# A slice-attention block after a GNN layer: paired heads, fp16 slice logits and a re-ordered slice loop

## What was changed

The slice logits take the row and the folded weights as fp16 high and low halves: three fp16 products in place of one fp32 product, and the row is turned as two fp16 halves. To have the halves ready, ScalarE and GpSimd make them one tile earlier, in another order, and TensorE turns the next tile at the end of a pass. In the chain between the loops, W_q W_k^T is formed once during the slice loop, and heads are taken in pairs on 128 partitions through block-diagonal operands; v is multiplied by W_out before the attention is applied, the softmax's division moves to the copies that leave PSUM, and copies are split between ScalarE and VectorE by halves. GpSimd clears the block operands before the slice loop. The diff, cut to its core:

```diff
-    wxs_dram = nc.dram_tensor("wxs_scratch", (P, KC, HG), F32, kind="Internal").ap()
+    wxs_dram = nc.dram_tensor("wxs_scratch", (P, 2, KC, HG), F16, kind="Internal").ap()
...
+            for cleared in (bfx4, wv_two, g_two, g_blocks, v_blocks, a_blocks):
+                pool.memset(cleared, 0.0).then_inc(mid_clear, 1)
...
             def halves(q, j):
-                if not isinstance(q, int) or q < T:
-                    row_lows(q, j)
-                if not isinstance(q, int) or q >= 2:
+                if not isinstance(q, int) or 2 <= q <= T + 1:
                     weight_lows(q - 2, (j - 2) % R)
+                if not isinstance(q, int) or q + 1 < T:
+                    row_lows(q + 1, (j + 1) % R)
                 if not isinstance(q, int) or 1 <= q <= T:
                     quotient(q - 1, (j - 1) % R)
 
+            row_lows(0, 0)
...
             def turn_f(t, j):
-                pe.wait_ge(f_xn_ready, t + 1)
+                pe.wait_ge(xl_ready, t + 1)
                 if not (isinstance(t, int) and t == 0):
                     pe.wait_ge(f_xT_ready, t)
-                for kc in range(KC):
-                    last = pe.transpose(ps[:, 5, kc * TN:(kc + 1) * TN], f_xn[:, j, kc * P:(kc + 1) * P], ident[0:TN, 0:TN])
+                for half, x_half in enumerate((f_xh, f_xl)):
+                    for kc in range(KC):
+                        last = pe.transpose(xt16[:, half * KC + kc, 0:TN], x_half[:, j, kc * P:(kc + 1) * P], ident16[0:TN, 0:TN])
                 last.then_inc(f_xt_done, 1)
 
             def logits(t, j):
...
                     pe.wait_ge(sub_ready, t - 1)
                 to = ps[0:TN, 4 if j % 2 == 0 else 7, :]
                 for kc in range(KC):
-                    pe.matmul(to, f_xT[:, j, kc, :], wxs[:, kc, :], start=(kc == 0), stop=False)
+                    for a, b in ((0, 0), (0, 1), (1, 0)):
+                        pe.matmul(to, f_xT[:, j, a, kc, :], wxs[:, b, kc, :], start=(kc + a + b == 0), stop=False)
                 pe.matmul(to, f_ones3, bxs, start=False, stop=True).then_inc(lg_done, 1)
...
             def slice_pass(p, j, front=True, back=True):
-                if front:
-                    turn_f(p, j)
                 if back:
                     gather_slices(p - 3, (j - 3) % R, isinstance(p, int) and p == 3, isinstance(p, int) and p == T + 2)
                 if front:
                     logits(p, j)
+                if not isinstance(p, int) or p + 1 < T:
+                    turn_f(p + 1, (j + 1) % R)
...
+            pe.wait_ge(qk_in, 32)
+            pe.transpose(ps[0:D, 6, 0:D], wq, ident[0:D, 0:D])
+            pe.transpose(ps[0:D, 6, D:2 * D], wk, ident[0:D, 0:D]).then_inc(mid_pe, 1)
+            slice_pass(1, 1, back=False)
+            pe.wait_ge(mid_dve, BY_DVE["qkT"])
+            for part in (TOP, BOTTOM):
+                last = pe.matmul(ps[part, 6, 2 * D:3 * D], wqkT[:, 0:D], wqkT[:, D:2 * D], start=True, stop=True)
+            last.then_inc(mid_pe, 1)
+            slice_pass(2, 2, back=False)
...
+            pe.wait_ge(mid_w_in, 16 * (PAIRS + 5))
+
+            def turn_s(k, banks):
+                for kc in range(KC):
+                    last = pe.transpose(ps[:, banks[kc], k % 2 * P:(k % 2 + 1) * P], s_sb[:, k, kc * P:(kc + 1) * P], ident[:, :])
+                return last
+
+            pe.wait_ge(mid_dve, BY_DVE["s0"])
+            turn_s(0, (4, 5))
+            pe.wait_ge(mid_act, BY_ACT["s1"])
+            turn_s(1, (4, 5)).then_inc(mid_pe, 1)
+            pe.wait_ge(mid_dve, BY_DVE["nr"])
+            pe.transpose(ps[0:PAIRS, 1, 0:P], nr, ident[:, :]).then_inc(mid_pe, 1)
+            pe.wait_ge(mid_dve, BY_DVE["s2"])
+            turn_s(2, (7, 0))
+            pe.wait_ge(mid_act, BY_ACT["s3"])
+            turn_s(3, (7, 0)).then_inc(mid_pe, 1)
+
+            def tokens(k):
+                pair, to = slice(k * P, (k + 1) * P), ps[:, 2 + k // 2, k % 2 * P:(k % 2 + 1) * P]
+                for kc in range(KC):
+                    pe.matmul(to, wfx[:, kc, pair], sT[:, kc, pair], start=(kc == 0), stop=False)
+                return pe.matmul(to, bfx4[:, pair], nr4, start=False, stop=True)
+
+            pe.wait_ge(mid_dve, BY_DVE["nr4"])
+            for half, name in enumerate(("low", "high")):
+                pe.wait_ge(mid_act, BY_ACT[f"sT_{name}"])
+                pe.wait_ge(mid_dve, BY_DVE[f"sT_{name}"])
+                tokens(2 * half)
+                tokens(2 * half + 1).then_inc(mid_pe, 1)
+
+            for half, name in enumerate(("low", "high")):
+                pe.wait_ge(mid_act, BY_ACT[f"tok_{name}"])
+                pe.wait_ge(mid_dve, BY_DVE[f"tok_{name}"])
+                pe.matmul(ps[:, 4 + half, 0:P], g_two, tokT[:, 2 * half:2 * half + 2, :].rearrange("p k g -> p (k g)"),
+                          start=True, stop=True).then_inc(mid_pe, 1)
+            for half in range(2):
+                pe.matmul(ps[:, (7, 0)[half], 0:P], wv_two, tokT[:, 2 * half:2 * half + 2, :].rearrange("p k g -> p (k g)"),
+                          start=True, stop=True).then_inc(mid_pe, 1)
+            for half, name in enumerate(("low", "high")):
+                pe.wait_ge(mid_act, BY_ACT[f"gT_{name}"])
+                pe.wait_ge(mid_dve, BY_DVE[f"gT_{name}"])
+                for k in (2 * half, 2 * half + 1):
+                    last = pe.matmul(ps[:, 1, k * G:(k + 1) * G], g_blocks[:, k, :], tokT[:, k, :], start=True, stop=True)
+            last.then_inc(mid_pe, 1)
+
+            for half, name in enumerate(("low", "high")):
+                pe.wait_ge(mid_act, BY_ACT[f"vT_{name}"])
+                pe.wait_ge(mid_dve, BY_DVE[f"vT_{name}"])
+                for k in (2 * half, 2 * half + 1):
+                    to = ps[:, 2 + half, k % 2 * C:(k % 2 + 1) * C]
+                    last = pe.matmul(to, v_blocks[:, k, :], wo[:, k, :], start=True, stop=k > 0)
+                    if k == 0:
+                        pe.matmul(to, f_first_row, bo, start=False, stop=True)
+                last.then_inc(mid_pe, 1)
+            pe.wait_ge(mid_act, BY_ACT["a_exp"])
             pe.wait_ge(wT_ready, T)
             for k in range(PAIRS):
...
+                for part in (TOP, BOTTOM):
+                    last = pe.matmul(ps[part, 6, k * G:(k + 1) * G], a_e[part, k, :], ident[part, part], start=True, stop=True)
             last.then_inc(mid_pe, 1)
...
+            pe.wait_ge(mid_act, BY_ACT["aT"])
+            pe.wait_ge(mid_dve, BY_DVE["aT"])
+            for k in range(PAIRS):
+                pe.matmul(ps[:, k, 0:C], a_blocks[:, k, :], vw[:, k, :], start=True, stop=True).then_inc(mid_pe, 1)
...
-            pe.wait_ge(mid_dve, 10)
-            pe.wait_ge(wT_ready, T)
+            pe.wait_ge(mid_dve, BY_DVE["t3"])
...
-                act.activation(f_xT[:, j].rearrange("p k n -> p (k n)"), ps[:, 5, 0:KC * TN], ACT.Copy).then_inc(f_xT_ready, 1)
+                act.activation(f_xT[:, j].rearrange("p h k n -> p (h k) n"), xt16[:, 0:2 * KC, 0:TN], ACT.Copy).then_inc(f_xT_ready, 1)
...
             def slice_pass(p, j):
                 if not isinstance(p, int) or p < T:
                     f_turned(p, j)
-                    row_highs(p, j)
                 if not isinstance(p, int) or 2 <= p <= T + 1:
                     weight_highs(p - 2, (j - 2) % R)
                 if not isinstance(p, int) or 1 <= p <= T:
                     exps(p - 1, (j - 1) % R)
+                if not isinstance(p, int) or p + 1 < T:
+                    row_highs(p + 1, (j + 1) % R)
                 if not isinstance(p, int) or p >= 3:
                     w_turned(p - 3)
...
+            act.wait_ge(mid_dve, BY_DVE["a_sub"])
+            act.activation(a_e.rearrange("p k g -> p (k g)"), a_e.rearrange("p k g -> p (k g)"), ACT.Exp, scale=SCALE
+                           ).then_inc(mid_act, 1)
+            act.wait_ge(mid_pe, BY_PE["vw_low"])
+            act.activation(vw[:, 0:2, :].rearrange("p k c -> p (k c)"), ps[:, 2, :], ACT.Copy).then_inc(mid_act, 1)
+            act.wait_ge(mid_pe, BY_PE["a_turned"])
+            act.activation(a_blocks[TOP, :, 0:G], ps[TOP, 6, 0:PAIRS * G].rearrange("p (k g) -> p k g", g=G), ACT.Copy).then_inc(mid_act, 1)
+            act.wait_ge(mid_dve, BY_DVE["a_r"])
+            for k in range(PAIRS):
+                act.wait_ge(mid_pe, BY_PE[f"t{k}"])
+                act.activation(t_half[:, 0, k, :], ps[:, k, 0:C], ACT.Copy, scale=a_r[:, k:k + 1]).then_inc(mid_act, 1)
...
-                    dve.wait_ge(f_xt_done, t - R + 1)
...
+            dve.wait_ge(mid_pe, BY_PE["scores"])
+            sc = ps[:, 1, 0:PAIRS * G].rearrange("p (k g) -> p k g", k=PAIRS)
+            c.link(dve.tensor_reduce(am, sc, AX_X, ALU.max))
+            dve.tensor_tensor(a_e, sc, am.unsqueeze(2).to_broadcast([P, PAIRS, G]), ALU.subtract).then_inc(mid_dve, 1)
+            dve.wait_ge(mid_act, BY_ACT["a_exp"])
+            c.link(dve.tensor_reduce(a_s, a_e, AX_X, ALU.add))
+            dve.reciprocal(a_r, a_s).then_inc(mid_dve, 1)
```

(158 more changed lines are left out.)

9 lines of the change are left out of this document (removed).

## The program it belongs to

```python
x = x + gnn(layernorm(x))                 # two SAGE layers over 3125 nodes; not touched by the change
f = layernorm(x)                          # (3125, 256)
slice_weights = softmax(((f @ W_x + b_x) @ W_slice + b_slice) / temperature)     # 8 heads x 64 slices
slice_token   = einsum('nc,ng->gc', f @ W_fx + b_fx, slice_weights) / (slice_weights.sum(nodes) + 1e-5)   # per head, 64 x 64
q, k, v = slice_token @ W_q, slice_token @ W_k, slice_token @ W_v
attn = softmax(q @ k.T * 64 ** -0.5)                                            # per head, 64 x 64
out_slice = attn @ v
x = x + einsum('gc,ng->nc', out_slice, slice_weights) @ W_out + b_out
```

## Where the time went without the edit

| what | us |
|---|---|
| time, median of 3 executions (lowest, highest) | 700.42 (694.88, 701.63) |
| profiled execution: own time, span | 702.59, 701.1 |
| TensorE busy over the span | 644.1 (92%) |
| slice loop, 540 to 590: TensorE busy, VectorE, ScalarE, GpSimd, of 50 us | 50.00, 34.63, 32.35, 32.30 |
| slice loop: start of one tile's logits to the next one's (556.79 to 561.04) | 4.25 |
| slice loop: one row's low half on GpSimd (L700) | 0.637 |
| first logits start, gathering ends | 503.86, 617.71 |
| products of tokens with W_q, W_k, W_v, and scores (L1063, L1064, L1067, L1073) | 1.96, 1.71, 1.71, 1.72 |
| granted TensorE clock at 500 to 520, 540 to 590, 617.6 to 625, 625 to 653.7, 653.7 to 660, 660 to 690 | 0.69, 1.00, 1.00, 0.50, 0.55, 1.00 |

### Its profile

The page is one execution under the profiler, slowest core; times in us unless marked ns, Lnnn a source line. Parts: engine busy times, 40 slices in busy tenths (PEclk is TensorE's granted clock), DMA queues, the critical chain, the costliest instruction groups (busy, mean ns, idle before and its releaser), DMA issues.

```text
span 701.1 us, 14153 instructions
## 1 busy us (share of the span) xinstructions
PE 644.1 (92%) x3955; PEld 462.4 (66%) x3955; DVE 372.0 (53%) x1021; ACT 291.3 (42%) x640; POOL 151.6 (22%) x214
## 2 busy tenths in 40 slices
PE   3988989999999999999999999999599999966893
PEld 3776877677777777777766666666246666644793
DVE  3658957775666666675222334333477767622231
ACT  2234656776666666665221000010156666611000
POOL 3270200000111101111120111101256666610141
PEclk9789999999999999999999999999789999985697
DMA  6232343001111111111274332123511100100262
GB/s 148 78 85 85 82 56 93 21 20 34 46 45 37 33 40 44 44 38 30 58 182 128 89 88 66 51 58 88 164 42 29 30 29 22 30 1 0 72 195 71
DMA packets 40479, 44.75 MB, mean 64 GB/s; under 512 B 9026, under 2 KB 36505, under 8 KB 40373
## 3 DMA queue, kind: packets, MB, share of 16 engines
q1 hardware_dynamic: 34069, 29.71, 15.8%
q0 software_dynamic: 6368, 14.51, 8.1%
HBM read 27.61 MB, written 16.54 MB: 63 GB/s over the span
## 4 chain that ended last, share of the span: by engine, by line
PE 83%; DVE 4%; issue 3%; DMA 2%; SPq 2%; POOL 2%; ACT 1%; DVEq 0%; POOLq 0%; ACTq 0%
PE ps L858 38%; PE ps L1005 6%; PE ps L776 6%; PE ps L762 6%; PE ps L796 5%; PE ps L768 5%; PE ps L1099 5%; DMA work<-in_x 2%; PE ps L996 1%; PE ps L1013 1%; SPq L380 1%; PE ps L1015 1%; PE ps L1014 1%; PE ps L752 1%; PE ps L1021 1%
## 5 line engine op out<-in xcount | busy, mean ns | idle before, releaser
L858 PE MATMUL ps<-y,adj 125*125 125x512 f16 x1250 | 302.0, 379 | 1.7 <-ACT adj L1159 1.7
L858 PEld LDWEIGHTS ps<-y,adj 125*125 (+1 forms) x1250 | 160.5, 136 | 76.7 <-ACT adj L1159 1.9
L1159 ACT ACTIVATE adj<-ps 128x500 f16<-128x500 f32 (+1 forms) x156 | 117.6, 758 | 58.4 <-PE ps L796 57.6
L1560 DVE SCALAR_TENSOR_TENSOR work<-ps,rcnt,work 125x256 f32<-125x256 f32 x100 | 48.2, 482 | 88.3 <-PE ps L858 51.9
L1390 DVE TENSOR_TENSOR work<-work,low_t 128x512 f16<-128x512 f16 x157 | 65.9, 420 | 24.0 <-PE ps L796 21.9
L1189 ACT ACTIVATE ps<-work 125x256 f32<-125x256 f32 x50 | 20.2, 405 | 124.1 <-DVE work L1560 124.1
L796 PEld LDWEIGHTS ps<-work 128*128 128x128 f16 x628 | 49.4, 98 | 29.7 <-DVE work L1391 0.7
L653 POOL DMA_DIRECT2D y_scratch<-work x24 | 12.9, 537 | 247.9 <-DVE work L1358 247.9
L1391 DVE TENSOR_TENSOR work<-work,key_t 128x500 f16<-128x500 f16 x157 | 64.5, 411 | 0.0
L796 PE MATMUL ps<-work 128*128 128x125 f16 x628 | 62.3, 221 | 0.1
L776 PE MATMUL ps<-wl,work 128*125 128x256 f32 x200 | 54.8, 398 | 6.2 <-DVE y L1358 5.8
(11 more groups left out here) (191 smaller groups left out, 767.6 us busy)
## 6 DMA issues: line engine op xcount, KB each, us to landing
work<-in_x SPq DMA_DIRECT2D x50, 112.0 KB
work<-xr_scratch SPq DMA_DIRECT2D x50, 112.0 KB
adj<-x_scratch SPq DMA_DIRECT2D x50, 112.0 KB
xr_scratch<-work POOLq DMA_DIRECT2D x25, 125.0 KB, 2.3
x_scratch<-work POOLq DMA_DIRECT2D x25, 125.0 KB, 2.2
out<-adj POOLq DMA_DIRECT2D x25, 125.0 KB, 2.3
y_scratch<-work POOLq DMA_DIRECT2D x24, 125.0 KB, 2.2
xr_scratch<-work SPq DMA_DIRECT2D x25, 112.0 KB
```

The lines of the kernel that those rows point to most:

```text
L858: last = pe.matmul(ps[0:TN, j % AGG_BANKS[k], :], adj[0:TN, t, bass.ds(TN * n, TN)], y[0:TN, t, :], start=(t == 0), stop=(t == LAST))
L1159: act.activation(adj[:, :, bass.ds(g * SUB * D5, SUB * D5)].rearrange("p s (q d) -> p q s d", q=SUB), ps[:, BANK[q % GC], 0:SUB * KEYS].re ...
L1560: last = dve.scalar_tensor_tensor(out=o, in0=ps[0:TN, j % AGG_BANKS[k], half * C:(half + 1) * C], scalar=rcnt[0:TN, bass.ds(n, 1)], in1=o, ...
```

## Measured

The kernel now needs 3.9% less time.

The changed kernel takes 672.02 us (median of 4 executions, 670.27 to 674.57), the kernel before 701.02 us (4 executions, 694.88 to 702.45): the ratio is 0.9605, 95% interval 0.9537 to 0.9673. The forecast was 671 us.

| stage | before, us | after, us | difference | forecast |
|---|---|---|---|---|
| span up to the first logits | 503.86 | 505.18 | +1.3 | part of "1 us gained" |
| slice loop, first logits to end of gathering | 113.9 | 107.1 | -6.8 | -10.5 |
| chain, to the first output matmul | 36.0 | 16.3 | -19.8 | -17.5 |
| outputs (12 matmuls x 25 tiles) | 34.5 | 31.7 | -2.8 | 0 |
| profiled span | 701.1 | 673.1 | -28.0 | -29 |

A forecast was written before the change was run, and what follows sets the result against it. TensorE, busy 50.00 of 50 us, was taken to bound the slice loop, and the chain to lie wholly on the path. 700.4 - 10.5 (slice loop) - 1 (first tiles) - 17.5 (chain) = 671.4 us; range 660 to 683.

The forecast's parts named there:

- 1 us gained: First three slice-loop tiles, clock 0.69: shorter logits gain about what clearing, earlier halves and added W_q W_k^T cost; 1 us gained.
- The chain: forecast 18.5 us: End of gathering to first output: 36.0 us, all on the path, rebuilt to some 18.5 with handoffs; 17.5 us removed.
- v times W_out: In the rebuilt chain: 4 us at half clock, with maximum, subtraction and exponential in its shadow.
- the last four products with their evictions: At the end of the rebuilt chain: four products with evictions take 4.5 us.
- the tokens: In the rebuilt chain: the tokens take 3.5 us.
- The output loop keeps its 34.5 us: Output loop behind the chain: its time stays at 34.5 us, no gain.
- 3.75 us per tile forecast: Slice loop: a tile falls from 4.25 us by 0.5 to 3.75, over 21 tiles: 10.5 us.
- TensorE's saving: Slice loop: fp16 logits about 1.3 us for 1.77, transposes 0.22 for 0.36; 0.6 us off, 3.65 per tile.
- the series of low weights, low row and quotient on GpSimd with ScalarE's high weights: Slice loop, one pass: 1.14, 0.64, 1.04 and 0.62 us in series, 3.44 and four handoffs, nearly as long as TensorE's tile.
- The other way that the forecast named: Slice loop and chain: series stretches tiles to 5 us, half clock leaves 10 us chain gain; 709 us, slower by over 1% 0.03.

## Afterwards

### Why the prediction was right in sum, and where its terms were wrong

The kernel became faster, 701.0 to 672.0 us, where 671 was forecast, because the chain between the two loops fell from 36.0 to 16.3 us, and with it the granted TensorE clock no longer fell: 19.8 us in the chain and 2.8 us in the outputs behind it. The slice loop gave 6.8 us more, less 1.3 us of a later start. The total was hit because terms missed in opposite directions, the stages behind the loop giving 5.1 us more than forecast and the loop with its start 6.0 us less; that these cancelled was luck.

- **The chain: forecast 18.5 us, measured 16.3.** That the whole stretch lies on the path, and that fewer and shorter products, copies on two engines by halves and 128 partitions would halve it, was right. The term was mis-sized in its parts: v times W_out had been put at 4 us at half clock and took 2.6, as the clock stayed at 1.00, and the last four products with their evictions took 3.4 for 4.5, but the tokens took 4.3 for 3.5. With the old slice loop put back beside the rebuilt chain, the chain took 15.9 us and the kernel 680.9 us, so this gain stands by itself.
- **"The output loop keeps its 34.5 us": wrong, 31.7.** Before, the clock was at 0.50 over the chain's last 28.7 us and 0.55 over the first 6.3 us of outputs. The step left out that a chain with fewer gaps keeps the clock up for what comes behind it. With idle TensorE time in the old chain filled by matmuls that nobody reads, the clock was 1.00 throughout, the old chain took 27.2 us, the outputs 31.8, and the kernel 689.9 us. So about half of what the change gained behind the slice loop (11.5 of 22.6 us) can be had in the old arrangement from the clock alone; the other half is the arrangement, 27.2 against 16.3 us in the chain at the same clock. The Trainium skill says the same of the clock's direction in "TensorE: Matmul & The Clock Gate", Part 1: the default state is throttled, and activity releases it. These runs agree: with more TensorE work in the old chain the granted clock there was 1.00 in place of 0.50.
- **The slice loop: 3.75 us per tile forecast, 4.00 measured; 10.5 us of gain forecast behind its first three tiles, 6.2 measured there.** TensorE's saving was sized rightly: forecast 3.65 per tile, and where nothing else stood in the way a tile took 3.74. The forecast also named what would stand in the way, the series of low weights, low row and quotient on GpSimd with ScalarE's high weights, 3.44 us and four handoffs, and its 3.75 is near what that series takes by itself: GpSimd stood idle 0.38 us per tile for VectorE's reciprocal, which leaves 3.6 of the 4.00. The step that failed is that this series was taken to run free of VectorE.
- **A multiplication that the sum did not have.** The new order puts GpSimd's low row in the moment when VectorE multiplies 125x8 sums. That took 0.17 us before and 0.64 after, ending with GpSimd's instruction, and reciprocal and quotient wait for it. So one ring of 4.0 us closes over each tile: high weights, low weights, low row with the multiplication held beside it, reciprocal, quotient. Two cuts into it show this. With GpSimd's low weights cut to half a tile took 3.74, with TensorE busy 50.00 of 50 us. Without the multiplication (and with it the factor of 256) half of the tiles took 3.74, but the mean fell only to 3.88: in three of 14 tiles the multiplication in VectorE's norm of a row now took 1.39 to 1.40 us beside GpSimd's low weights, in place of 0.40, and these tiles took 4.2. The Trainium skill, "SBUF — State Buffer", section "Who interferes with whom", says that VectorE's `tensor_scalar` can take two ports, and that whichever of VectorE and GpSimd comes second then fully blocks. For the multiplication of the sums the trace agrees: it began 0.08 us after GpSimd's instruction, and the two ended at 564.48 and 564.45 us. For the norm it does not by the recorded starts: VectorE began 0.09 us before GpSimd and was still the one held up.
- **The start: 1 us gained forecast, 0.7 lost.** The first logits came 1.3 us later (505.18 against 503.86), because the turn now waits for both halves of a row (0.42 us on ScalarE and 0.66 on GpSimd), and the first three tiles gained 0.6 us.
- **The other way that the forecast named, 5 us a tile and a slow chain (709 us), did not come.** Putting ScalarE's exponential ahead of its high weights lengthened a tile to 4.27 us and the kernel to 681.9 us, still far from it.

Open: how the rebuilt chain would do at a clock of 0.50 was not tried, so the halves of the chain's gain are known only from the old arrangement's side. No run left out the multiplication and kept the norm clear of GpSimd as well, so it is not shown that the multiplication alone accounts for all of the 0.26 us between 4.00 and 3.74.

### What to carry to other kernels

Where TensorE bounds a software-pipelined loop and its own pass is shortened (here 4.25 to 3.74 us), write down every ring of the other engines, with each engine's order as an edge of it and with what an instruction costs beside another engine's, before claiming the saving: here a ring of 4.0 us stood in the way, 0.5 us of it a VectorE instruction held beside GpSimd's, and half of the saving was lost to it. Price a serial stretch together with what runs behind it: here the chain with gaps on TensorE was paid for twice, in its own products and in 2.8 us of the next loop. A sum that comes out right is no proof of its terms; compare stage by stage.

### What was not expected of the hardware

A VectorE multiplication of 125x8 elements took 0.17 us in the kernel before, where GpSimd's instruction beside it ended 0.1 us after its start, 0.61 to 0.70 us beside a 125x256 subtraction on GpSimd, and 1.02 to 1.11 us beside one of 125x512: each time it ended within 0.1 us of GpSimd's instruction. The multiplication in the norm, of 125x256 elements, took 1.39 to 1.40 us beside the larger subtraction in place of 0.40. VectorE's sum and its subtraction from PSUM took 0.69 us beside GpSimd's instructions, and a reciprocal 0.20, as in the kernel before. And 49 matmuls added to a kernel, none of them read by anything, shortened it by 1.4% (0.7 to 2.0%).
